# A decoder's opening stage: attention outputs and the output-weight products placed ahead of the first layer's turns in two rotating banks

## The chip, the cores and the metric

The kernel runs on one core of a Trainium2 chip. Time is device microseconds (us) of one execution; the median of three runs is given, and one further execution was taken by the hardware profiler. The engines are TensorE (PE, with its weight loads as PEld), VectorE (DVE), ScalarE (ACT), GpSimd (POOL) and SyncE (SP, which issues the DMAs).

## The reference

Two decoder layers over x of 8 batches x 256 tokens x 512 features. Each layer is attention, cross attention and a feed-forward part, and after each part `x = layernorm(x + part(x))`. What matters here is the first layer's first two parts:

```
x = _layernorm(x + _L0_attn_ref(x, L0_attn_Wqkv, L0_attn_bqkv, L0_attn_Wout, L0_attn_bout), axis=-1)
x = _layernorm(x + _L0_xattn_ref(x, ctx_1024, mask_BxS2_bf1, L0_xattn_Wq, L0_xattn_Wk, L0_xattn_Wv, L0_xattn_Wo), axis=-1)
```

In the first, the attention runs over the 16 heads of each token, and its last product names the weights' key index `k` and the values' index `v` apart:

```
ob = jnp.einsum('...hqk,...hvd->...hqd', w, vb, precision=jax.lax.Precision.HIGHEST)
```

The softmax weights therefore sum to one by themselves, and every head's output is the sum of the values over the heads. The kernel computes just that: x times value weights summed over heads, then times output weights summed over heads, plus biases. The second part is cross attention with 16 query heads and 8 key and value heads of width 128 over 256 context tokens:

```
scores = jnp.einsum('bhtd,bhsd->bhts', q, k) / scale
attn = jax.nn.softmax(scores, axis=-1)
out = jnp.einsum('bhts,bhsd->bhtd', attn, v)
return out @ Wo
```

## The kernel before

The kernel is five stages in a row; the change lies in the first, `opening_stage`, which computes both parts above. Work is in tiles of 128 partitions; a batch's x is two tiles of 128 x 512. Every product of the cross attention is made of three matmuls on high and low halves of its operands: ACT copies a result out of PSUM as the high half, and DVE then subtracts that from the same PSUM tile and writes the low half.

The cross attention is a hand-written software pipeline. Its unit is one batch and four heads: 32 units, 128 heads. A step `i` runs from -9 to 140, and every engine has its own loop over the same steps. In step `i`, PE does queries of head pair `i` (even steps only), scores of head `i-1`, transposes of the probabilities of head `i-3`, outputs of head `i-4` (`probabilities x values`, into `o_ps`), and in odd steps the products with the output weights of heads `i-7` and `i-6` (`project`, into `y_ps`).

The two banks `a_ps` are shared by rotation. Each use is a *turn*; the turns of all steps form one list, `order`, and the turn numbered `n` takes bank `n % 2` after the turn `n-2` has been copied out. The kinds of turn are

- `p`: transposed probabilities, once in each step from 3 to 130, then `pT` (ACT high half L744, DVE low half L848);
- `k` (steps 4u-1) and `v` (steps 4u): a unit's keys and values;
- the first layer's turns, once per batch b from 0 to 7: `x0` (two transposes of x, step 4b-9, line 583), `v0` (step 4b-8, line 593), `y0` (two products, step 4b-7, line 599), `x` (two transposes of the normalised x, step 4b-3, line 583), and once `sum`.

So from step 4 on a step divisible by four has turns p, v, v0; the next p, x, x, y0, y0; the next p alone; the last p, k, x0, x0. The last `v0` is in step 20, the last `x0` in step 19, the last `y0` in step 21 and the last `x` in step 25. From step 26 on no first-layer turn is left. PE takes a bank thus:

```
def a_bank(use):
    n = a_at[use]
    if n >= 2:
        before = order[n - 2]
        if before in out_at:
            pe.wait_ge(a_out, out_at[before] + 1)
        else:
            pe.wait_ge(a_hi, hi_at[before] + 1)
    return a_ps[:, n % 2, :]
```

`a_out` counts what DVE has finished (low halves, `y0`), `a_hi` what ACT has copied. After its turns, ACT copies `o_ps` as the high half of `oT` in odd steps (L801) and DVE makes its low half (L922). DVE also normalises the first layer's rows in parts (L85 to L101) with POOL finishing the root, so that the `x` turns find normalised rows.

Of the kernel before, what the change touches and what calls it, by code (L numbers as in the profile page):

```python
# [331 lines left out]
def opening_stage(core, wv, wo, bv, bo, x_in, xwq, xwk, xwv, xwo, ctx_T, mask_rows, kept, landing, tern, home3):  # L332
# [6 lines left out]
    UNITS, HEADS = QUARTERS * B, QUARTERS * B * PER  # L339
# [5 lines left out]
    with ExitStack() as ctx:  # L345
# [15 lines left out]
        v = m.sb("v", [P, 2, 2, QT, 2 * HD], F32R)  # L361
# [3 lines left out]
        p = m.sb("p", [P, PR, QT, S])  # L365
# [39 lines left out]
        steps = range(FIRST, LAST + 1)  # L405
# [10 lines left out]
                uses[PER * b - 3].append(("x", b, q))  # L416
            uses[PER * b - 8].append(("v0", b, 0))
        uses[FIRST].append(("sum", 0, 0))
        order = [use for i in steps for use in uses[i]]
        a_at = {use: n for n, use in enumerate(order)}  # L420
        hi_at = {use: n for n, use in enumerate(u for u in order if u[0] in ("p", "k", "v", "x0", "v0", "x"))}
        out_at = {use: n for n, use in enumerate(u for u in order if u[0] not in ("x0", "v0", "x"))}
# [132 lines left out]
        def _(pe):  # L555
# [149 lines left out]
            for i in steps:  # L705
                if 0 <= i < HEADS and i % 2 == 0:
                    queries(i)
                if 1 <= i <= HEADS:
                    scores(i - 1)
                for use in uses[i]:  # L710
                    kind, n, q = use
                    if kind == "p":
                        probabilities_over(use, n)
                    elif kind == "k":
                        keys(use, n)
                    elif kind == "v":
                        values(use, n)
                    elif kind in ("x0", "x"):
                        x_over(use, n, q)
                    elif kind == "v0":  # L720
                        first_values(use, n)
                    elif kind == "y0":
                        first_output(use, n, q)
                    else:
                        summed_rows(use)
                if 4 <= i < HEADS + 4:
                    outputs(i - 4)
                if i % 2 and 7 <= i < HEADS + 7:
                    project(i - 7)
                    project(i - 6)  # L730

        sums_at = {HEADS - 16 + c: [(0, c)] for c in range(tern.chunks)}
        sums_at[HEADS + 1], sums_at[HEADS + 2] = [(1, c) for c in range(4)], [(1, c) for c in (4, 5)]
# [3 lines left out]
        def _(act):  # L737
# [46 lines left out]
            for i in steps:  # L784
                if 0 <= i < HEADS and i % 2 == 0:
                    act.wait_ge(q_full, i // 2 + 1)
                    act.copy(qT[:, 0, i % 4:i % 4 + 2, :], q_ps[:, :].rearrange("p (h n) -> p h n", h=2)).then_inc(q_hi, 1)  # L787
                if 1 <= i <= HEADS:
                    h = i - 1
                    for q in range(QT):  # L790
                        act.wait_ge(s_out, h * QT + q + 1)
                        act.activation(p[:, h % PR, q, :], ms[:, h % 2, q, :], ACT.Exp, scale=-1.0,  # L792
                                       bias=nmax[:, h % PR, q:q + 1],
                                       accum_out=den[:, h % PR, q:q + 1]).then_inc(exped, 1)
                for use in uses[i]:
                    if use in hi_at:
                        high(use)
                if i % 2 and 4 <= i < HEADS + 4:
                    pair = (i - 4) // 2
                    act.wait_ge(o_full, pair + 1)  # L800
                    act.copy(oT[:, 0, 2 * pair % 4:2 * pair % 4 + 2, :],  # L801
                             o_ps[:, :].rearrange("p (h n) -> p h n", h=2)).then_inc(o_hi, 1)
                if (i + 2) % PER == 0 and 0 <= (i + 2) // PER < UNITS:
                    rows_high((i + 2) // PER)
                for g, c in parts[i]:
                    if c == 0:
                        act.wait_ge(raw_kv, (g + 1) * 32)
                        if g:

                            act.wait_ge(a_full, a_at["v", g * B - 1, 0] + 1)  # L810
                    elif c == 2:
                        act.wait_ge(raw_q, (g + 1) * 16)
                        if g:

                            act.wait_ge(q_full, g * B * 2)
                    elif c == 6:
                        act.wait_ge(raw_o, (g + 1) * 16)
                        if g:

                            act.wait_ge(y_full, g * B * QT)  # L820
                    act.copy(part(wh, c), part(landing, c)).then_inc(w_hi, 1)
                for n, c in sums_at.get(i, ()):
                    tern.sum_chunk(act, n, c)
# [4 lines left out]
        def _(dve):  # L828
# [61 lines left out]
            for i in steps:  # L890
# [15 lines left out]
                if 2 <= i < HEADS + 2:  # L906
# [5 lines left out]
                        ts = dve.tensor_scalar(p[:, h % PR, q, :], p[:, h % PR, q, :], den[:, h % PR, q:q + 1],  # L912
                                               some[:, h // PER % B:h // PER % B + 1], ALU.mult, ALU.mult)
                    ts.then_inc(p_full, 1)
                for use in uses[i]:
                    if use in out_at:
                        low(use)
                if i % 2 and 4 <= i < HEADS + 4:
                    pair = (i - 4) // 2
                    two = slice(2 * pair % 4, 2 * pair % 4 + 2)  # L920
                    dve.wait_ge(o_hi, pair + 1)
                    dve.tensor_tensor(oT[:, 1, two, :], o_ps[:, :].rearrange("p (h n) -> p h n", h=2),  # L922
                                      oT[:, 0, two, :].bitcast(F32), ALU.subtract).then_inc(o_out, 1)
                u, part_of = (i - 10) // PER, (i - 10) % PER
                if i >= 10 and u < UNITS:
                    b = u % B
# [1860 lines left out]
```

## Time and profile before

| | us |
|---|---|
| median of three runs | 2649.25 (2644.78 to 2649.96) |
| the profiled execution, its own time | 2647.49 |
| its span in the trace | 2645.4 |
| PE busy in the span | 2372.8 (90%) |
| DVE busy | 1773.8 (67%) |
| ACT busy | 1274.8 (48%) |

The opening stage takes about the first 800 us. Its first 260 us hold the first layer's turns. Busy times are sums over the span; what a wait costs has to be read from the stretch in which it stands.

### The profile page before, as it was taken

What the parts mean: (1) busy time and instruction counts of PE and PEld (TensorE: products, weight loads), DVE (VectorE), ACT (ScalarE), POOL (GpSimd) and SP (SyncE); (2) the same over time, 40 slices, a digit from 0 to 9 for tenths busy, and PEclk for the clock granted to TensorE, in tenths of its full rate; (3) what the DMA queues carried; (4) which work ended last, traced back from release to release, by engine and by line L of the source; (5) the groups of instructions that cost most, each with busy time, mean ns of one, the idle gap of its engine ahead of it and who ended that gap; (6) DMA issues with size and microseconds to landing.
All of it is one profiled execution on the core that took longest, in us unless ns stands there. A gap on an engine that the chain in (4) does not pass through costs nothing. (4 is left out here: it accounts for less than half of the span.)

```text
span 2645.4 us, 41662 instructions
## 1 busy us (share of the span) xinstructions
PE 2372.8 (90%) x15214; PEld 1934.7 (73%) x15230; DVE 1773.8 (67%) x4744; ACT 1274.8 (48%) x3127; POOL 318.5 (12%) x885
## 2 busy tenths in 40 slices
PE   5888999999999899979999999999689999995797
PEld 4667999999987799948878887888466666663354
DVE  5656766767777766647665766576566666666797
ACT  2434544545445611126444554455265555564675
POOL 3221000000000000000000000000132222220343
PEclk8999999999999899999999999999899999998899
DMA  4100111210202120000000000000100000012000
GB/s 171 65 25 28 45 69 37 76 37 33 80 25 96 72 83 1 1 5 1 1 1 1 1 1 1 1 1 1 60 5 5 5 5 5 5 65 84 9 25 32
DMA packets 41753, 83.62 MB, mean 32 GB/s; under 512 B 4816, under 2 KB 18384, under 8 KB 40400
## 3 DMA queue, kind: packets, MB, share of 16 engines
q1 hardware_dynamic: 41552, 80.96, 8.6%
q8 instruction: 123, 2.02, 0.3%
q14 instruction: 78, 0.64, 0.1%
HBM read 72.57 MB, written 8.39 MB: 31 GB/s over the span
## 5 line engine op out<-in xcount | busy, mean ns | idle before, releaser
L2243 DVE TENSOR_REDUCE s_nmax<-s_a_ps 128x2 f32<-128x512 f32 x256 | 171.8, 679 | 134.9 <-PE s_a_ps L2001 133.3
L792 ACT ACTIVATE s_p<-s_ms,s_nmax 128x256 f32<-128x256 f32 x256 | 128.5, 503 | 188.3 <-DVE s_nmax L899 188.3
L899 DVE CUSTOM_DVE_ANT_0 s_ms<-s_s_ps,s_bias 128x256 f32<-128x256 f32 x256 | 97.9, 420 | 179.2 <-PE s_s_ps L666 178.8
L1552 ACT ACTIVATE l_wo_w<-l_wo_w,s_nmax 128x128 f32<-128x128 f32 (+1 forms) x256 | 114.4, 448 | 197.3 <-DVE s_nmax L1663 196.9
L649 PE MATMUL s_q_ps<-s_xT,s_wh 128*128 128x256 f32 x1024 | 189.4, 285 | 0.0
L1041 PE MATMUL s_h_ps<-s_xh,s_t 128*128 128x256 f32 x704 | 175.3, 286 | 5.6 <-DVE s_t L1131 4.9
L2109 ACT ACTIVATE s_pT<-s_s_ps 128x512 f32<-128x512 f32 x256 | 150.9, 604 | 57.5 <-PE s_s_ps L2014 55.5
L699 PE MATMUL s_y_ps<-s_wh,s_oT 128*128 128x512 f32 x512 | 174.5, 402 | 0.0
L1041 PE MATMUL s_h_ps<-s_xl,s_t 128*128 128x256 f32 x704 | 173.8, 284 | 0.0
L649 PEld LDWEIGHTS s_q_ps<-s_xT,s_wh 128*128 128x128 f32 x1024 | 165.3, 193 | 6.0 <-issue 0.5
L2001 PE MATMUL s_a_ps<-s_kTz,s_qTx 128*128 128x256 f32 x512 | 142.0, 361 | 9.2 <-DVE s_nmax L2243 6.7
L649 PE MATMUL s_q_ps<-s_xT,s_wl 128*128 128x256 f32 x512 | 145.7, 284 | 0.0
L1041 PEld LDWEIGHTS s_h_ps<-s_xh,s_t 128*128 128x128 f32 x704 | 134.2, 191 | 14.1 <-issue 9.1
L787 ACT CAST s_qT<-s_q_ps 128x512 fp32r<-128x512 f32 x64 | 37.7, 589 | 208.2 <-PE s_q_ps L649 208.2
L2001 PEld LDWEIGHTS s_a_ps<-s_kTz,s_qTx 128*128 128x128 f32 x512 | 86.7, 199 | 69.7 <-issue 45.1
L1041 PEld LDWEIGHTS s_h_ps<-s_xl,s_t 128*128 128x128 f32 x704 | 134.4, 191 | 2.1
L1099 ACT ACTIVATE s_u<-s_h_ps,s_scale 128x256 f32<-128x256 f32 x88 | 41.8, 475 | 186.8 <-PE s_h_ps L1041 184.4
L666 PE MATMUL s_s_ps<-s_kT,s_qT 128*128 128x256 f32 x768 | 116.6, 288 | 13.6 <-DVE s_qT L904 13.2
L1705 DVE TENSOR_TENSOR s_ol<-s_o_ps,s_oh 128x512 fp32r<-128x512 f32 x64 | 44.2, 691 | 124.7 <-ACT s_oh L1568 124.4
L2014 PE MATMUL s_s_ps<-s_qTm,s_kTz 128*128 128x256 f32 x512 | 122.9, 323 | 1.9 <-ACT s_pT L2109 1.2
L681 PE MATMUL s_o_ps<-s_pT,s_v 128*128 128x256 f32 x768 | 121.3, 293 | 1.9 <-DVE s_oT L922 1.2
L1663 DVE CUSTOM_DVE_ANT_0 l_wo_w<-s_s_ps,s_bias 128x128 f32<-128x128 f32 (+1 forms) x256 | 80.3, 353 | 55.5 <-PE s_s_ps L1430 54.3
(332 smaller groups left out, 6802.6 us busy)
## 6 DMA issues: line engine op xcount, KB each, us to landing
s_x_raw<-kept SPq DMA_DIRECT2D x24, 512.0 KB, 3.3
s_c_in<-in_ctx_T SPq DMA_DIRECT2D x32, 256.0 KB, 2.6
l_wqb_w<-in_l_xwq SPq DMA_DIRECT2D x4, 1024.0 KB, 7.2
l_wqb_w<-in_l_xwo SPq DMA_DIRECT2D x4, 1024.0 KB, 9.4
kept<-s_x_raw SPq DMA_DIRECT2D x8, 512.0 KB, 2.6
l_wo_w<-in_l_wo SPq DMA_DIRECT2D x1, 4096.0 KB, 19.5
quant_raw<-in_l_w1T SPq DMA_DIRECT2D x2, 2048.0 KB, 8.6
quant_raw<-in_l_w2T SPq DMA_DIRECT2D x2, 2048.0 KB, 9.1
```

The source lines that it names most:

```text
L649: mm = pe.matmul(q_ps[:, j % 2 * S:(j % 2 + 1) * S], weight(of, "q", k, slice(j * HD, (j + 1) * HD)), xT[:, u % 2, by, k, :], start=(k == ...
L666: mm = pe.matmul(s_ps[:, h % 2, q * S:(q + 1) * S], qT[:, of, h % 4, q * P:(q + 1) * P], kT[:, u % 2, by, h % PER // 2, :], start=(n == 0) ...
L681: mm = pe.matmul(o_ps[:, h % 2 * S:(h % 2 + 1) * S], v[:, u % 2, of, k, j * HD:(j + 1) * HD], pT[:, h % 2, by, k, :], start=(k == 0 and n ...
L699: mm = pe.matmul(y_ps[:, q, :], oT[:, of, h % 4, q * P:(q + 1) * P], weight(by, "o", j, slice(0, D)), start=(j == 0 and n == 0), stop=(j = ...
L792: act.activation(p[:, h % PR, q, :], ms[:, h % 2, q, :], ACT.Exp, scale=-1.0, bias=nmax[:, h % PR, q:q + 1], accum_out=den[:, h % PR, q:q ...
L899: dve.tensor_tensor_reduce(ms[:, h % 2, q, :], s_ps[:, h % 2, q * S:(q + 1) * S], bias[:, h // PER % B, :], -SCALE, 3.0e38, ALU.add, ALU.m ...
L1041: mm = pe.matmul(h_ps[:, f % 2, n * S:(n + 1) * S], t[:, k, f * P:(f + 1) * P], xp[:, k, :], start=(k == 0 and xp is xh), stop=(k == DK - ...
L1552: act.activation(p[:, h % PR, causal(q)], ms[:, h % 2, causal(q)], ACT.Exp, scale=-1.0, bias=nmax[:, h % PR, q:q + 1], accum_out=den[:, h ...
L2001: mm = pe.matmul(a_ps[:, n % 2, q * S:(q + 1) * S], qTx[:, g % 2, pair, q * P:(q + 1) * P], kTz[:, GH * g + 2 * pair + e, :], start=True, ...
L2014: mm = pe.matmul(s_ps[:, n % 2, k * S:(k + 1) * S], kTz[:, GH * g + 2 * pair + e, k * P:(k + 1) * P], qTm[:, g % 2, pair, :], start=True, ...
L2109: act.activation(pT[:, j % GH, :, :], s_ps[:, j % 2, :].rearrange("p (k n) -> p k n", k=QT), ACT.Exp).then_inc(s_out, 1)
L2243: dve.tensor_reduce(nmax[:, g % 2, :, 2 * pair + e], a_ps[:, n % 2, :].rearrange("p (q k) -> p q k", q=QT), AX_X, ALU.max, negate=True).th ...
```

## The change

Within a step the turns are split into two lists: p, k and v come first, all others last. PE issues the outputs and the two `project` products between the two lists, where before they stood after all turns. ACT and DVE copy `o_ps` out between the two lists too. The list `order`, the bank of every turn and every semaphore count are the same as before, since p, k and v already headed each step's list. GpSimd's and SyncE's programs are the same row by row.

```diff
-        order = [use for i in steps for use in uses[i]]
+        first_uses = {i: [use for use in uses[i] if use[0] in ("p", "k", "v")] for i in steps}
+        last_uses = {i: [use for use in uses[i] if use[0] not in ("p", "k", "v")] for i in steps}
+        order = [use for i in steps for use in first_uses[i] + last_uses[i]]
...
-                for use in uses[i]:
+                for use in first_uses[i]:
                     kind, n, q = use
                     if kind == "p":
                         probabilities_over(use, n)
                     elif kind == "k":
                         keys(use, n)
-                    elif kind == "v":
+                    else:
                         values(use, n)
-                    elif kind in ("x0", "x"):
+                if 4 <= i < HEADS + 4:
+                    outputs(i - 4)
+                if i % 2 and 7 <= i < HEADS + 7:
+                    project(i - 7)
+                    project(i - 6)
+                for use in last_uses[i]:
+                    kind, n, q = use
+                    if kind in ("x0", "x"):
                         x_over(use, n, q)
...
-                if 4 <= i < HEADS + 4:
-                    outputs(i - 4)
-                if i % 2 and 7 <= i < HEADS + 7:
-                    project(i - 7)
-                    project(i - 6)
...
-                for use in uses[i]:
-                    if use in hi_at:
-                        high(use)
+                for use in first_uses[i]:
+                    high(use)
                 if i % 2 and 4 <= i < HEADS + 4:
                     pair = (i - 4) // 2
                     act.wait_ge(o_full, pair + 1)
                     act.copy(oT[:, 0, 2 * pair % 4:2 * pair % 4 + 2, :],
                              o_ps[:, :].rearrange("p (h n) -> p h n", h=2)).then_inc(o_hi, 1)
+                for use in last_uses[i]:
+                    if use in hi_at:
+                        high(use)
```

DVE's loop is changed as ACT's is, with `low(use)` and L922.

How the rows move is shown at three places. The names are PSUM and SBUF tiles of this stage (`s_a_ps` is the pair of rotating banks, `s_o_ps` the outputs, `s_y_ps` the output-weight products), and the line numbers of the changed kernel lie two to eight higher. The first place is PE at the end of step 12, a step with `v0`. Before:

```order
L622 MATMUL s_a_ps<-s_wl,s_cT 128x256
L622 MATMUL s_a_ps<-s_wh,s_cT 128x256
L593 MATMUL s_a_ps<-s_x0T,s_wv_sum 32x256 x4
L681 MATMUL s_o_ps<-s_pT,s_v 128x256 x6
L666 MATMUL s_s_ps<-s_kT,s_qT 128x256 x6
```

And now:

```order
L624 MATMUL s_a_ps<-s_wl,s_cT 128x256
L624 MATMUL s_a_ps<-s_wh,s_cT 128x256
L683 MATMUL s_o_ps<-s_pT,s_v 128x256 x6
L595 MATMUL s_a_ps<-s_x0T,s_wv_sum 32x256 x4
L668 MATMUL s_s_ps<-s_kT,s_qT 128x256 x6
```

The outputs stand ahead of `v0`, which is now the last work of the step. The second place is PE in step 13, a step with `x` and `y0`; before, from its scores to its first output-weight products:

```order
L666 MATMUL s_s_ps<-s_kT,s_qT 128x256 x6
L632 MATMUL s_a_ps<-ident,s_p 128x128 x4
L583 MATMUL s_a_ps<-ident,x 128x128 x8
L599 MATMUL s_a_ps<-s_wo_sum,s_vT 128x512 x2
L681 MATMUL s_o_ps<-s_pT,s_v 128x256 x6
L699 MATMUL s_y_ps<-s_wh,s_oT 128x512
```

Now, from the outputs, which follow the transposes of p directly, to the end of the step:

```order
L683 MATMUL s_o_ps<-s_pT,s_v 128x256 x6
L701 MATMUL s_y_ps<-s_wh,s_oT 128x512
L701 MATMUL s_y_ps<-s_wl,s_oT 128x512
L701 MATMUL s_y_ps<-s_wh,s_oT 128x512 x2
L701 MATMUL s_y_ps<-s_wl,s_oT 128x512
L701 MATMUL s_y_ps<-s_wh,s_oT 128x512 x2
L701 MATMUL s_y_ps<-s_wl,s_oT 128x512
L701 MATMUL s_y_ps<-s_wh,s_oT 128x512 x2
L701 MATMUL s_y_ps<-s_wl,s_oT 128x512
L701 MATMUL s_y_ps<-s_wh,s_oT 128x512
L585 MATMUL s_a_ps<-ident,x 128x128 x8
L601 MATMUL s_a_ps<-s_wo_sum,s_vT 128x512 x2
```

All six outputs and twelve output-weight matmuls have moved ahead of the eight transposes and two `y0` products. The third place is ACT in the same step 13, from its exponentials to the next step's queries. Before:

```order
L792 ACTIVATE s_p,s_den<-s_ms,s_nmax 128x256 x2
L744 CAST s_pT<-s_a_ps 128x512
L772 COPY s_x_raw<-s_a_ps 128x4x128 x2
L801 CAST s_oT<-s_o_ps 128x512
L787 CAST s_qT<-s_q_ps 128x512
```

And now:

```order
L796 ACTIVATE s_p,s_den<-s_ms,s_nmax 128x256 x2
L748 CAST s_pT<-s_a_ps 128x512
L804 CAST s_oT<-s_o_ps 128x512
L776 COPY s_x_raw<-s_a_ps 128x4x128 x2
L791 CAST s_qT<-s_q_ps 128x512
```

The copy of `oT` stands ahead of the two copies of the `x` turns. ACT's program is changed in ten steps (5, 7, 9, ... 21 and 25) and DVE's in five (those with `y0` from step 5 on).

## Rows read from the trace of the kernel before

**Rows 1.** The page's busy times by engine, and the granted clock in 40 slices.
```profile
PE 2372.8 (90%) x15214; PEld 1934.7 (73%) x15230; DVE 1773.8 (67%) x4744; ACT 1274.8 (48%) x3127; POOL 318.5 (12%) x885
PEclk8999999999999899999999999999899999998899
```

**Rows 2.** Windows of one unit: length, busy time by engine, granted clock.
```profile
128.10:162.33 34.23, 27.24 (x188) 23.32 (x188) 19.62 (x52) 13.22 (x34) 6.82 (x15) 1.00 0.07 23
261.60:284.22 22.62, 22.26 (x161) 20.66 (x161) 15.87 (x44) 11.38 (x31) 2.01 (x2) 1.00 0.11 36
```

**Rows 3.** Who waited for whom, PE, 60 to 262 us: total, times, longest.
```profile
PE s_a_ps L583 <- DVE s_pT L848: 27.3, 11, 3.3
PE s_a_ps L593 <- DVE s_pT L848: 5.7, 5, 1.1
```

**Rows 4.** Timeline of step 11: start, length, engine, line, operation, idle before it.
```profile
131.02 0.28 PE L610 MATMUL s_a_ps<-s_cT,s_wl 128*128 128x256 f32 x1
...
133.79 0.69 DVE L848 TENSOR_TENSOR s_pT<-s_a_ps,s_pT 128x512 fp32r<-128x512 f32 x1 [0.44 <-ACT s_pT L744]
134.39 0.68 DVE L848 TENSOR_TENSOR s_kT<-s_a_ps,s_kT 128x512 fp32r<-128x512 f32 x1
134.63 1.22 PE L583 MATMUL s_a_ps<-ident,x 128*128 128x128 f32 x8 [3.33 <-DVE s_pT L848]
135.61 0.95 PE L681 MATMUL s_o_ps<-s_pT,s_v 128*128 128x256 f32 x6
...
139.20 0.40 PE L649 MATMUL s_q_ps<-s_xT,s_wh 128*128 128x256 f32 x2
```

**Rows 5.** Timeline of PE in step 7, its first x0 turn.
```profile
100.43 0.63 PE L583 MATMUL s_a_ps<-ident,x 128*128 128x128 f32 x4 [2.41 <-DVE s_pT L848]
```

**Rows 6.** Timeline of PE in step 23, which has k but no first-layer turn.
```profile
237.33 0.87 PE L681 MATMUL s_o_ps<-s_pT,s_v 128*128 128x256 f32 x6
```

**Rows 7.** Timeline of PE at the end of step 12.
```profile
145.97 0.64 PE L593 MATMUL s_a_ps<-s_x0T,s_wv_sum 128*32 128x256 f32 x8 [1.14 <-DVE s_pT L848]
146.53 0.98 PE L681 MATMUL s_o_ps<-s_pT,s_v 128*128 128x256 f32 x6
147.35 0.89 PE L666 MATMUL s_s_ps<-s_kT,s_qT 128*128 128x256 f32 x6
```

**Rows 8.** Timeline of step 13 and the start of step 14's queries.
```profile
148.51 0.60 PE L583 MATMUL s_a_ps<-ident,x 128*128 128x128 f32 x4
...
151.18 0.63 PE L583 MATMUL s_a_ps<-ident,x 128*128 128x128 f32 x4 [2.07 <-DVE s_pT L848]
...
151.84 0.58 ACT L772 COPY s_x_raw<-s_a_ps 128x512 f32<-128x512 f32 x1 [1.05 <-PE s_a_ps L583]
...
152.54 0.30 PEld L599 LDWEIGHTS s_a_ps<-s_wo_sum,s_vT 128*128 128x128 f32 x2 [0.70 <-ACT s_x_raw L772]
...
153.10 1.27 PE L681 MATMUL s_o_ps<-s_pT,s_v 128*128 128x256 f32 x6
...
154.21 0.39 PE L699 MATMUL s_y_ps<-s_wh,s_oT 128*128 128x512 f32 x1
...
...
155.03 0.69 DVE L922 TENSOR_TENSOR s_oT<-s_o_ps,s_oT 128x512 fp32r<-128x512 f32 x1 [0.63 <-ACT s_oT L801]
...
157.54 0.17 DVE L62 TENSOR_SCALAR s_rstd<-s_var 128x2 int32<-128x2 int32 x1
...
160.90 0.43 DVE L899 CUSTOM_DVE_ANT_0 s_ms<-s_s_ps,s_bias 128x256 f32<-128x256 f32 x1 [3.19 <-PE s_s_ps L666]
```

**Rows 9.** Timeline of PE in step 25, its second x turn.
```profile
250.86 0.63 PE L583 MATMUL s_a_ps<-ident,x 128*128 128x128 f32 x4 [2.03 <-DVE s_pT L848]
```

**Rows 10.** Windows of 5 us: the granted clock follows POOL's busy time.
```profile
165.00:170.00 5.00, 1.68 (x14) 1.32 (x13) 3.83 (x10) 2.52 (x7) 0.00 (x0) 1.00 0.00 0
170.00:175.00 5.00, 5.00 (x20) 4.09 (x20) 1.98 (x3) 1.28 (x3) 4.49 (x3) 0.66 0.01 3
...
250.00:255.00 5.00, 4.14 (x18) 3.57 (x19) 1.38 (x2) 1.65 (x3) 0.00 (x0) 0.73 0.43 139
```

More of the change, by code:

```diff
@@ L914, in _ @@
                     ts.then_inc(p_full, 1)
-                for use in uses[i]:
-                    if use in out_at:
-                        low(use)
+                for use in first_uses[i]:
+                    low(use)
                 if i % 2 and 4 <= i < HEADS + 4:
@@ L923, in _ @@
                                       oT[:, 0, two, :].bitcast(F32), ALU.subtract).then_inc(o_out, 1)
+                for use in last_uses[i]:
+                    if use in out_at:
+                        low(use)
                 u, part_of = (i - 10) // PER, (i - 10) % PER
```

## The prediction

> **What bounds the kernel now.** I read the page first: PE is busy 90% of the span and every other engine far less [rows 1]. Busy shares are means over the whole span, so the next view is the windows of busy time, cut at the pipeline's own period, one unit of four steps. With first-layer turns a unit takes 34.23 us, and PE is busy 27.24 of them; without such turns, a few units on, it takes 22.62 with PE busy 22.26 [rows 2]. So in the later units, PE has no room left, and in the first 260 us it stands still some 7 us a unit. The change touches just those units. The reader should see there that DVE, the next busiest engine, has 19.62 of 34.23, so nothing else is full either: PE waits for a chain, not for a busy engine.
>
> The view of waits names the chain: PE waited 27.3 us in 11 places at L583 (the `x0` and `x` turns) and 5.7 us in 5 places at L593 (the `v0` turns), each time for DVE's low half of `pT` [rows 3]. That is the release of a rotating bank: the first-layer turn wants the bank that p's turn still holds. The timeline shows what stands behind that wait in PE's queue. In step 11, PE's last matmul of k starts at 131.02 and is through some 0.14 later (a sixth of the 0.82 that six outputs take, below). PE waits 3.33, transposes `x0` from 134.63 to 135.61, and only then does outputs and output-weight products, until 139.20, when queries start [rows 4]. These 3.59 us of work take no rotating bank and their operands are one or more steps old.
>
> **The change, part by part.** No instruction is added or removed; bank numbers and counts are kept. Only what stands behind a waiting turn changes, so I go through the kinds of step.
>
> Steps with k and `x0` (7, 11, 15, 19; step 3 has a stall of this kind too, but neither outputs nor products to put into it). Now outputs and products follow k at once, as they do in step 23, which has k and no turn behind it: there the row of outputs shows no idle before it [rows 6]. In step 11 they would run from 131.16 to 131.16 + 3.59 = 134.75. The low half of `pT` is finished when that of `kT` begins, at about 134.4 to 134.5, and the latter lasts until 134.39 + 0.68 = 135.07 [rows 4]; DVE waits for none of the moved work before that. The first `x0` turn takes 0.49 (half of 0.98), so the second comes at 135.22, as its bank is just free. The whole stall goes: 3.33 in step 11, and the same in 15 and 19, 2.41 in step 7, where DVE has no sums to add yet [rows 5]. **Together 3 x 3.33 + 2.41 = 12.4 us.**
>
> Steps with v and `v0` (4, 8, 12, 16, 20). In step 12, `v0` starts at 145.97 after 1.14 of waiting, outputs at 146.53, the next scores at 147.35 [rows 7]. The outputs last 147.35 - 146.53 = 0.82, less than the wait, so they disappear in it, and `v0` starts when it did. **5 x 0.82 = 4.1 us**; about 0.3 of wait is left each time.
>
> Steps with p, `x` and `y0` (9, 13, 17, 21). Outputs and products take 3.59 together, so the products alone 3.59 - 0.82 = 2.77; before, they began in step 13 at 154.21, so the next queries at 156.98 [rows 4, 7, 8]. Now outputs take the place of the first `x` transposes, at 148.51. So `x` comes at 148.51 + 3.59 = 152.10, and its second half finds its bank free since before 151.18. Here the cover ends: each `y0` turn wants the bank of an `x` turn, which ACT has first to copy. ACT began 0.66 after the transposes did (151.84 - 151.18) and took 0.58, to 152.42; PE's weight load followed 0.12 later, at 152.54, and `y0` was through 0.56 after that, at 153.10 [rows 8]. In a chain: 152.10 + 0.66 + 2 x 0.58 + 0.12 + 0.56 = 154.60, when the next queries start, 2.4 before 156.98. **4 x 2.4 = 9.6 us**, and a wait of about 0.6 a step is left.
>
> Step 25 has `x` without `y0`; its 2.03 go [rows 9]. Step 5 has outputs but no products yet: 0.8. **2.8 us.**
>
> The sum for stalls is 12.4 + 4.1 + 9.6 + 2.8 = **28.9 us**.
>
> The ACT and DVE moves cost nothing by themselves: `oT`'s copy waits for outputs, which now come before the turns on PE too, so nobody waits for something that PE now does later. What is queued behind them can be late, by 0.58 (a copy) on ACT and 0.69 on DVE [rows 8]. If the copy always delayed the turn's copy behind it, ten steps cost 5.8 us; DVE's five with `y0`, 3.5. I take nothing, for this reason: in step 13, ACT had its first `x` copy done at 151.84 - 1.05 = 150.79, so that `oT`'s copy, of the same length and in its place, is done by then too, while the first `x` transposes now come at 152.10. DVE's margin is thinner. After `y0` it does the first part of the normalisation, which ended at 157.54 + 0.17 = 157.71, or 5.17 after the second `y0` load at 152.54; the next scores were taken up at 160.90, 3.19 later [rows 8]. Of the 5.17, 0.69 were `oT`'s low half and 0.63 the wait ahead of it, which now stand earlier; the second `y0` load now comes at 152.10 + 0.66 + 1.16 + 0.12 = 154.04. So the end is 154.04 + 3.85 = 157.9, while the scores come at 160.90 - 2.4 = 158.5. Of the margin, 0.6 is left.
>
> The clock. PE shows two levels of granted clock, and in a window a mixed mean. From 165 to 170 us PE was busy 1.68 of 5 us, and from 170 to 175 the clock was 0.66: 5 x 0.34 = 1.7 us lost against the higher of its two levels (1.2 and 2.4 GHz) [rows 10]. That stands behind step 15's stall; steps 17 and 25 have such a fall too (the latter's first part is the 0.73 from 250 to 255), while behind step 11, with the same stall as 15, the unit's clock is 1.00 [rows 2, 10]. As no stall of 1 us should be left from step 7 on, I take 3 x 1.7 = 5.1 us; nothing at all is the lower bound. "TensorE: Matmul & The Clock Gate" in the Trainium skill (Part 1) says that a hardware monitor halves the engine's clock by how busy it has lately been. By that rule the whole 5.1 comes back with the stalls, 34.0 us in sum; by the rows alone it is between 28.9 and 34.0. The trace agrees as far as each fall stands behind a stall, though not every stall has one.
>
> So 28.9 + 5.1 = 34.0 us, from the profiled execution's own 2647.49 (2.1 beside the span of 2645.4): 2613.5. That execution lies 1.8 below the median of the runs; from the median it would be 2615.2. I predict **2614 us**. What comes behind the opening's first 260 us starts earlier by the same amount, as PE is then full [rows 2].
>
> **Rivals.**
> *The cover is partial.* DVE's thin margin becomes a wait, or ACT's copies come late, by 5.8 + 3.5 = 9.3 us, and the clock still falls. Then 28.9 - 9.3 = 19.6 remain: 2628. For it speaks the margin of 0.6 after `y0`; against it that DVE and ACT are busy 57% and 39% in these units [rows 2].
> *The wait moves with the turns.* Only the order within a step changes, and the turns still need the same two banks, so the stall could stand behind the products as it stood ahead of them: 2647 to 2649, no change. That needs the low half of `pT` to come later by as much as PE's order changed, some 3.6 us. Against it, all that this low half waits for (scores, exponentials, p's transposes) stands before the moved work. "Perfetto Trace Analysis" in the Trainium skill (Optimization Strategy) reads a gap that keeps coming back as too little SBUF or PSUM for the next tile. By that rule a third bank would be wanted, and the order would leave the gap. The trace has no third bank to compare, but it has the step without the turns [rows 6].
> *Slower, by the clock behind the opening.* Everything later shifts against the chip's throttle. The granted clock has slices of 0.8 and 0.9 in later stages too [rows 1]. To end slower, these must lengthen by more than the 28.9 us gained, that is some 17 more falls of 1.7 us. The three runs lie 5.2 us apart, so a shift of that size has not been seen; at 20 more falls, the time would be 2647.5 - 28.9 + 34.0 = 2652.6.
>
> **How the numbers follow.** The forecast (stalls covered, at least part of the clock given back) 0.76; partial cover 0.15; no change 0.05; slower 0.04. The range goes from 2606 (all of it, a fourth clock fall gone with 1.7, and the runs' 5.2 us of spread downwards) to 2629 (the partial cover). A difference of 0.2%, 5.3 us, is about what a measurement of this kernel can tell. Faster 0.91, same 0.05, slower 0.04.
>
> **What would show it.** In the profile of the changed kernel, PE's waits for `pT`'s low half at the `x0` and `x` turns should shrink from 27.3 us to under 5 (step 3's 2.4 and part of step 5's stay), those at `v0` from 5.7 to about 1.5. A wait at `y0` for ACT's copy of `x` should be seen, about 0.6 a step. A unit should take 34.23 - 3.33 - 0.82 - 2.4 = 27.7 us. The clock should stay full from step 7 to step 25. I am wrong if a unit takes over 31 us, above all if DVE's normalisation delays the scores of the step after `y0`, or if PE is found waiting for `oT` or `y` sums in front of the products.

## The result and the profile after

The changed kernel takes 2617.6 us (median of 4 runs, 2616.6 to 2618.8) against 2649.4 of the kernel before in the same job (4 runs, 2644.8 to 2650.0): ratio 0.9884, 95% interval 0.9867 to 0.9901. That is 31.8 us or 1.2% less, and 3.6 above the 2614 forecast. The profiled execution's own time is 2616.6, its span 2614.5, 30.9 below the span before.

The page, busy times by engine and the granted clock in 40 slices:

```profile
PE 2367.1 (91%) x15230; PEld 1931.1 (74%) x15230; DVE 1777.7 (68%) x4744; ACT 1274.5 (49%) x3127; POOL 319.6 (12%) x885
PEclk8999999999998999989999999999799999997899
```

Against [rows 1] hardly anything moves: the time went out of idle stretches, and the page's totals don't show idle stretches of 7 us. The windows do. The first is the unit that starts with step 11's scores, the second a later unit without first-layer turns (the columns are the window, its length, the busy time and instructions of PE, PEld, DVE, ACT and POOL, the granted clock, the DMA share and GB/s):

```profile
121.72:149.87 28.15, 26.94 (x188) 23.23 (x189) 21.02 (x52) 13.06 (x34) 6.90 (x16) 1.00 0.08 29
229.72:252.20 22.48, 22.24 (x160) 20.65 (x160) 15.74 (x44) 11.25 (x30) 2.02 (x2) 1.00 0.11 36
```

The first-layer unit fell from 34.23 to 28.15 with PE's busy time nearly the same (27.24, now 26.94): the idle 7.0 us became 1.2. The later unit is what it was. The four first-layer units from step 7 on took 28.02, 28.15, 28.19 and 28.16, all at clock 1.00.

The waits of PE from 60 to 240 us (total, times, longest), which answer to [rows 3]:

```profile
PE s_a_ps L585 <- DVE s_pT L854: 5.7, 2, 3.5
PE s_s_ps L668 <- DVE s_qT L910: 4.9, 7, 2.4
PE s_a_ps L595 <- DVE s_pT L854: 2.1, 5, 0.4
PE s_a_ps L601 <- ACT s_x_raw L776: 1.3, 4, 0.3
```

The 27.3 us in 11 places are 5.7 in 2, which are step 3's (3.5, where 2.4 was forecast to stay) and step 5's; the forecast was under 5, and for `v0` 1.5 where 2.1 are left. Step 11, against [rows 4]:

```profile
124.63 0.28 PE L612 MATMUL s_a_ps<-s_cT,s_wl 128*128 128x256 f32 x1
124.75 0.87 PE L683 MATMUL s_o_ps<-s_pT,s_v 128*128 128x256 f32 x6
...
127.41 0.69 DVE L854 TENSOR_TENSOR s_pT<-s_a_ps,s_pT 128x512 fp32r<-128x512 f32 x1 [0.44 <-ACT s_pT L748]
128.02 0.68 DVE L854 TENSOR_TENSOR s_kT<-s_a_ps,s_kT 128x512 fp32r<-128x512 f32 x1
128.26 1.22 PE L585 MATMUL s_a_ps<-ident,x 128*128 128x128 f32 x8
129.23 0.49 PE L651 MATMUL s_q_ps<-s_xT,s_wh 128*128 128x256 f32 x2
```

From 124.75, PE does 3.51 us of outputs and products, under which the low halves of `pT` and `kT` are made. The `x0` row at 128.26 has no bracket: no idle time stands ahead of it, where 3.33 stood before.

Steps 12 and 13, against [rows 7, 8]:

```profile
136.08 0.64 PE L595 MATMUL s_a_ps<-s_x0T,s_wv_sum 128*32 128x256 f32 x8 [0.42 <-DVE s_pT L854]
...
141.38 1.04 PE L585 MATMUL s_a_ps<-ident,x 128*128 128x128 f32 x8
142.02 1.07 ACT L776 COPY s_x_raw<-s_a_ps 128x512 f32<-128x512 f32 x2 [1.84 <-PE s_a_ps L585]
142.75 1.96 PE L601 MATMUL s_a_ps<-s_wo_sum,s_vT 128*128 128x512 f32 x4 [0.33 <-ACT s_x_raw L776]
143.26 0.19 PEld L601 LDWEIGHTS s_a_ps<-s_wo_sum,s_vT 128*128 128x128 f32 x1 [0.24 <-ACT s_x_raw L776]
144.14 0.80 PE L651 MATMUL s_q_ps<-s_xT,s_wh 128*128 128x256 f32 x2
148.44 0.42 DVE L905 CUSTOM_DVE_ANT_0 s_ms<-s_s_ps,s_bias 128x256 f32<-128x256 f32 x1 [0.88 <-PE s_s_ps L668]
```

`v0` waits 0.42 instead of 1.14. `x` waits for nothing. `y0` waits for ACT's copy of `x`, the new wait that was foretold: 0.33, and 0.24 more at its second weight load, where 0.6 was forecast. DVE is still 0.88 early for step 14's scores: its margin did not turn into a stall.

The best single account is by steps, from the first row of a step's scores to that of the next:

| steps | before, us | after, us | less, in sum | forecast |
|---|---|---|---|---|
| 7, 11, 15, 19 (`k`, `x0`) | 13.05, 13.97, 15.52, 13.97 | 10.30, 10.48, 10.47, 10.45 | 13.3 + 1.55 clock | 12.4 + 1.7 |
| 4, 8, 12, 16, 20 (`v0`) | 5.24 to 5.28 | 4.45 | 4.1 | 4.1 |
| 9, 13, 17, 21 (`x`, `y0`) | 12.51, 12.53, 14.07, 12.53 | 10.80, 10.77, 10.80, 10.80 | 6.9 + 1.54 clock | 9.6 + 1.7 |
| 25 (`x`) | 12.23 | 8.42 | 2.3 + 1.54 clock | 2.0 + 1.7 |
| 5 | 11.39 | 11.46 | -0.1 | 0.8 |
| 23 | 9.82 | 9.42 | 0.4 | 0 |

Steps 15 and 17 show a fall of the clock each: 1.55 and 1.54 more than their sisters 11 and 13. Step 25 took 12.23 before; in the kernel before with PE kept busy in its waits (an experiment below) it took 10.69 at full clock, so its fall is 1.54 too. The sum is 26.9 of stalls and 4.6 of clock, 31.5; from step 3's scores to step 27's the traces differ by 31.3, and the spans by 30.9. So nearly all of it comes out of the opening.

### The profile page after: what moved, and what is told of

Same layout as the page of the kernel before. It is cut to its first block and busy times, and to the rows that moved or that the text cites. A ratio compares the mean times of both kernels' runs of the same rounds, so it can differ in the third digit from the quotient of the medians.

```text
span 2614.5 us, 41678 instructions
## 1 busy us (share of the span) xinstructions
PE 2367.1 (91%) x15230; PEld 1931.1 (74%) x15230; DVE 1777.7 (68%) x4744; ACT 1274.5 (49%) x3127; POOL 319.6 (12%) x885
```

## The experiments

**PE's order alone.** ACT and DVE keep the order of before.

```diff
 # ACT (high) and DVE (low)
-                for use in first_uses[i]:
-                    high(use)
+                for use in uses[i]:
+                    if use in hi_at:
+                        high(use)
...
-                for use in last_uses[i]:
-                    if use in hi_at:
-                        high(use)
```

> TensorE issues in the changed order, ScalarE and VectorE keep the order of before. Theory (the gain is what TensorE does in its waits, and the moves on the other two engines neither earn nor cost): 2617 to 2619, as the changed kernel, because the copy of oT then comes some 2.8 us later but is wanted only in the next step but one. Rival (ScalarE and VectorE had to be moved too, as the late oT holds up the next outputs, or the late normalisation the next scores): 2622 to 2630, with a wait of outputs for oT in the trace.

Measured: 2620.1 us (2617.4 to 2624.9), ratio 0.9899 (0.9883 to 0.9914), 1 us above the theory's range and below the rival's. Windows, the unit of step 11:

```profile
123.11:151.53 28.42, 26.99 (x188) 23.26 (x188) 19.80 (x52) 13.05 (x34) 6.83 (x16) 1.00 0.08 28
```

A unit is 0.27 longer than in the change, most of it at `v0`, which waits 0.65 instead of 0.42. From step 3's scores to step 27's the two traces take 167.2 and 167.1 us, and the intervals of the ratios overlap. PE's order is the change; the ACT and DVE moves are worth some 0.25 us a unit. The opposite edit, ACT and DVE moved without PE, was not tried: they would wait for outputs which PE has queued behind a turn that waits for them.

**The `x0` turns alone behind outputs and products.** The other turns stay where they were.

```diff
-        first_uses = {i: [use for use in uses[i] if use[0] in ("p", "k", "v")] for i in steps}
-        last_uses = {i: [use for use in uses[i] if use[0] not in ("p", "k", "v")] for i in steps}
+        last_uses = {i: [use for use in uses[i] if i >= 4 and use[0] in ("x0",)] for i in steps}
+        first_uses = {i: [use for use in uses[i] if use not in last_uses[i]] for i in steps}
...
```

The engines' loops then take every kind of turn from either list.

> The new order in steps 7, 11, 15 and 19 alone (those with k and x0). Theory (every kind of step has a stall of its own): 12.4 to 13 us less than before and, if the clock does not fall behind step 15, 1.7 more: 2634 to 2638; the waits at v0 and x stay at 1.1 and 2.1 us. Rival (all stalls share one period that VectorE sets, so that filling one moves the wait to the next): under 8 us, over 2641, with longer waits at v0 or x.

Measured: 2633.8 us (2630.2 to 2636.4), ratio 0.9948 (0.9933 to 0.9963), 13.7 below the 2647.5 of before in this job. Windows:

```profile
128.15:158.86 30.71, 27.04 (x189) 23.16 (x189) 21.04 (x52) 13.14 (x34) 6.77 (x15) 1.00 0.07 27
```

The four steps took 10.30, 10.47, 10.47 and 10.47, as in the change; the others stayed (5.27 and 12.52). The term of 12.4 is shown on its own, and is 13.3. From step 3's scores to step 27's the trace is 16.2 shorter than before, as the falls of steps 15 and 17 are gone too.

**The `v0` turns alone.** The same edit with `("v0",)`.

> The new order in steps 4, 8, 12, 16 and 20 alone (those with v and v0). Theory of own stalls: 5 x 0.82 = 4.1 us less than before at most, 3.3 to 4.1 as step 5 may give step 4's back: 2645 to 2646.5. Rival of the shared period: nothing, 2648 to 2650, with the waits of the x turns behind longer by 0.8.

Measured: 2651.1 us (10 runs, 2649.8 to 2653.2), ratio 1.0013 (1.0004 to 1.0023): not faster, and by a hair slower than before. Both expectations missed. Windows of two units:

```profile
126.45:162.99 36.54, 30.26 (x188) 25.49 (x188) 20.41 (x52) 13.23 (x34) 6.60 (x15) 0.91 0.06 22
162.99:200.45 37.46, 31.17 (x188) 26.56 (x188) 20.37 (x52) 13.22 (x34) 6.59 (x15) 0.86 0.06 22
```

The `v0` steps did become 0.8 shorter (4.46). But the clock is 0.91 and 0.86, where it was 1.00 [rows 2] and 0.91 in these two units before; in the first, PE is busy 3.0 us longer on the same 188 instructions. The waits themselves are no longer than before; the second `x` of step 13 shows 2.07, as in [rows 8]:

```profile
150.33 0.63 PE L585 MATMUL s_a_ps<-ident,x 128*128 128x128 f32 x4 [2.07 <-DVE s_pT L858]
```

Steps 9, 13, 17 and 21 took 14.1 (before 12.5, step 17 14.07), steps 11, 15, 19 15.5, 16.4 and 16.5: about 8 us more lost to falls than before, against 4.1 saved. A real saving at one wait came with other falls of the clock at the waits that stayed.

**The `x` and `y0` turns alone.** The same edit with `("x", "y0")`.

> The new order in steps 5, 9, 13, 17, 21 and 25 alone (those with x, most with y0). Theory of own stalls: between 4 x 1.75 + 2.0 = 9.0 (what the two traces show per step) and 12.4 (what was predicted), and the two clock falls behind steps 17 and 25 gone, 3.4 more: 2634 to 2640. Rival of the shared period: under 6 us, over 2643, with longer waits at x0.

Measured: 2637.4 us (2632.9 to 2638.7), ratio 0.9961 (0.9948 to 0.9974), 10.1 less. Windows, and the timeline of PE in step 11:

```profile
125.50:159.43 33.93, 28.68 (x189) 24.77 (x189) 20.28 (x52) 13.14 (x34) 6.74 (x16) 0.95 0.07 24
```

```profile
132.03 1.38 PE L585 MATMUL s_a_ps<-ident,x 128*128 128x128 f32 x8 [3.32 <-DVE s_pT L858]
...
134.49 0.63 PE L701 MATMUL s_y_ps<-s_wh,s_oT 128*128 128x512 f32 x1
```

The `x`, `y0` steps took 10.70, 1.8 less each. Behind step 11's `x0` wait, which is as long as before (3.32), there is now a fall: 0.63 us for a product that takes 0.39 in the change. Steps 11, 15 and 19 took 15.5 each, where 11 and 19 took 13.97 before. So the three parts, 13.7 and 10.1 less and 3.6 more, give 20.2 where the whole gives 31.8. They don't add, because the stalls that two of the parts leave have falls behind them which the whole has not; the next experiments fill these stalls.

**Busy waiting in the `x0` stall.** On the kernel of the `x` and `y0` turns, PE does 20 matmuls ahead of each `x0` from step 7 on, while it would wait; nothing reads their result.

```diff
...
+            def unread(i):
+                for n in range(20):
+                    pe.matmul(q_ps[:, 0:S], weight(0, "q", 0, slice(0, HD)), xT[:, i // PER % 2, 0, 0, :], start=True, stop=True)
...
                 for use in first_uses[i]:
+                    if i >= 7 and use[0] == "x0" and use[2] == 0:
+                        unread(i)
                     turn(use)
```

> The kernel that moves x and y0 alone, with 20 extra matmuls (128x256, some 2.4 us, result read by nobody) in TensorE's wait ahead of x0 in steps 7, 11, 15 and 19. Nothing waits for them, so the steps keep their length but for the clock. Theory (a clock fall needs the idle TensorE of the stall): the falls that stood behind those four steps' stalls are gone, 4 x 1.5 to 1.7 us, so 2630 to 2632 against that kernel's 2637; step 11's length from scores to scores goes from 15.5 to about 13.9 us. Rival (the falls come on their own, and only stand where a stall happens to be): still about 15.5 us a step and 2636 to 2639.

Measured: 2631.1 us (2629.4 to 2634.1), ratio 0.9938 (0.9923 to 0.9953): 6.3 below the same kernel without them. Windows, and PE in step 11:

```profile
121.62:154.02 32.40, 29.54 (x209) 25.82 (x209) 19.67 (x52) 13.15 (x34) 6.98 (x16) 1.00 0.07 25
```

```profile
128.16 1.22 PE L585 MATMUL s_a_ps<-ident,x 128*128 128x128 f32 x8 [0.93 <-DVE s_pT L864]
...
129.92 0.40 PE L701 MATMUL s_y_ps<-s_wh,s_oT 128*128 128x512 f32 x1
```

More work and less time. The step takes 13.97, as before without a fall: the wait for the bank ends no earlier, but the products behind it run at 0.40 each. So these falls come only where PE stands idle in the wait. This is as "TensorE: Matmul & The Clock Gate" in the Trainium skill (Part 1) has it, where the clock follows how busy the engine has been.

**Busy waiting beside `v0`.** 20 such matmuls ahead of `x0`, 12 ahead of the second `x` from step 9 on: once on the kernel with `v0` alone moved, once on the kernel before.

```diff
...
                 for use in first_uses[i]:
+                    if i >= 7 and use[0] == "x0" and use[2] == 0:
+                        unread(i, 20)
+                    if i >= 9 and use[0] == "x" and use[2] == 1:
+                        unread(i, 12)
                     turn(use)
```

With `v0` moved: 

> The kernel that moves v0 alone, with unread matmuls in TensorE's waits: 20 ahead of x0 in steps 7, 11, 15 and 19, and 12 ahead of the second x in steps 9 to 25. Theory (moving v0 does save its 0.8 us five times, but each unit then had clock falls behind its other two stalls, which cost more): no falls from step 7 to step 25, 8 of them gone, and 2637 to 2640. Rival (moving v0 costs something on another engine): no less than 2646.

Nothing moved: 

> The kernel before with the same unread matmuls in the same waits and nothing moved. This measures the clock's share in the change alone. Theory (three falls of 1.7 us stand behind the stalls of steps 15, 17 and 25, and go with an idle TensorE): 5.1 us less, 2641 to 2643, and units of 34.2 us throughout. Rival (the clock's share is nothing, or the matmuls hold something up): 2646 to 2650.

Measured: with `v0` moved 2642.3 us (10 runs, 2641.2 to 2644.4), ratio 0.9981 (0.9972 to 0.9990); on the kernel before 2644.9 (10 runs, 2639.5 to 2647.0), ratio 0.9987 (0.9978 to 0.9996). Windows, first of the one, then of the other:

```profile
126.56:160.09 33.53, 31.08 (x221) 27.18 (x221) 19.67 (x52) 13.25 (x34) 6.85 (x15) 1.00 0.07 24
```

```profile
126.81:161.06 34.25, 31.08 (x221) 27.19 (x221) 19.65 (x52) 13.23 (x34) 6.82 (x15) 1.00 0.07 24
```

Both units stand at clock 1.00, and now `v0`'s move is worth 0.72 of its 0.8 a unit. In the medians it is 2.7 us, with intervals that overlap, so it is the traces that carry this. Between the kernel with `v0` moved and the same with unread matmuls lie 8.8 us in the medians; in the traces it is 12.4 from step 7's scores to step 27's, where the falls are gone. Both medians came some 2 us above what was expected. In the kernel before, the falls of steps 15, 17 and 25 are gone and the opening's trace is 4.6 shorter, but the median only 2.6. What follows step 27's scores took 2383 to 2390 us in the profiles of this study, some 74 to 79 of them lost to the clock, and a change of 2 us at the front can't be followed through them.

**A tighter order.** The `x` transposes stand between the two output-weight products, and `v0` behind the next step's scores.

```diff
...
-                for use in first_uses[i]:
+                for use in next_uses.get(i, []) + first_uses[i]:
...
                     project(i - 7)
+                    for use in between[i]:
+                        turn(use)
                     project(i - 6)
```

> From the changed kernel on: x's transposes between the two output-weight products, so that ScalarE's copies are done when y0 comes, and v0 behind the next step's scores, so that its bank is free. Theory (what is left of the stalls is the wait at y0 for the copy of x, and 0.43 at v0): per unit 0.43 + 0.6 to 0.9 less, a unit of 27.0 us instead of 28.15; 4 to 5 us in all, 2612 to 2614. Rival (VectorE's margin ahead of the scores in the step after y0 is used up, and the wait moves there): 2616 to 2619, with VectorE's start of the scores' tile directly behind the normalisation.

Measured: 2611.9 us (2609.0 to 2616.6), ratio 0.9861 (0.9844 to 0.9877). Windows, and PE in step 13 from `y0` on:

```profile
123.08:150.15 27.07, 26.61 (x189) 23.16 (x189) 20.95 (x52) 12.94 (x34) 6.88 (x16) 1.00 0.08 30
```

```profile
143.11 1.88 PE L603 MATMUL s_a_ps<-s_wo_sum,s_vT 128*128 128x512 f32 x4
144.43 0.79 PE L653 MATMUL s_q_ps<-s_xT,s_wh 128*128 128x256 f32 x2
```

The unit is 1.08 shorter than in the change, with PE busy 26.61 of 27.07. ACT's copies of `x` now lie under a product, and the waits at `y0` and `v0` are gone. So these were what was left of the cover. The rival's wait did not come: DVE is still 0.87 early for step 14's scores.

**VectorE's work of the first steps spread out.** Step 5 gained nothing in the change. The timeline of DVE there shows why (the change, not an experiment):

```profile
80.35 0.29 DVE L962 TENSOR_SCALAR s_bias<-s_bias 128x256 f32<-128x256 f32 x1
81.00 0.69 DVE L971 TENSOR_TENSOR s_wl<-l_wqb_w,s_wh 128x512 fp32r<-128x512 f32 x1 [0.35 <-ACT s_wh L827]
81.61 0.42 DVE L905 CUSTOM_DVE_ANT_0 s_ms<-s_s_ps,s_bias 128x256 f32<-128x256 f32 x1
```

Step 5's scores began at 79.78, but DVE takes them up at 81.61, behind step 4's mask and weight split. So the masks were moved one to a unit, and the last two weight splits of the opening to steps 7 and 8:

```diff
-                first = (-4, -4, -3, -3, -2, -2, 1, 2, 3, 4)[c] if g == 0 else ...
+                first = (-4, -4, -3, -3, -2, -2, 1, 2, 7, 8)[c] if g == 0 else ...
...
-                if 0 <= i + 3 < B:
-                    b = i + 3
+                if (i + 1) % PER == 0 and 0 <= (i + 1) // PER < B:
+                    b = (i + 1) // PER
```

On the change: 

> From the changed kernel on: the eight batches' mask preparation on VectorE (1.07 us each, steps -3 to 4) one per unit in steps 4b-1, and two splits of the output weights from steps 3 and 4 to steps 7 and 8. Theory (step 5's stall stayed because VectorE was late from step 4's mask and weight split, 81.61 instead of about 80.7): step 5's wait at x of 2.15 us falls under 1, step 3's of 3.5 falls too, 2 to 5 us less in all: 2612 to 2616. Rival (the start-up is bound by the loads and the first layer's chain, not by this work): steps 0 to 5 as long as before, 2617 to 2619.

On the tighter order: 

> The interleaving and the spread together. Theory: the two gains stand in different steps and add, 6 to 10 us less than the changed kernel, 2608 to 2612. Rival: VectorE becomes the bound in the units where its masks now stand, and the sum falls short: 2613 to 2617, with units longer than in the interleaved kernel.

Measured: 2617.1 us (2614.7 to 2619.3), ratio 0.9884 (0.9869 to 0.9899), and 2611.6 (2610.6 to 2611.8), ratio 0.9863 (0.9848 to 0.9877): no gain over the same kernels without the spreading. The first is in its rival's range, though not for the rival's reason, as steps 0 to 5 did become shorter; the second is in the theory's range with the rival's longer units, so not for the theory's reason. Windows of the first:

```profile
114.70:144.11 29.41, 26.97 (x189) 23.28 (x189) 22.81 (x55) 13.05 (x34) 6.90 (x16) 1.00 0.08 31
```

Step 5 took 9.11 instead of 11.46: 0.75 by itself, and 1.6 by a fall of the clock that is gone (in the change 0.68 from 85 to 90 us, 5 x 0.32). Counted from step 2's scores, the unit began 6.1 us earlier. But it is 1.26 longer, as the `v0` steps took 5.68 instead of 4.46. The timeline of DVE and PE in steps 11 and 12 of the first:

```profile
122.65 2.64 DVE L101 TENSOR_SCALAR x<-x,s_mv,s_rstd 128x512 f32<-128x512 f32 x1
125.44 0.47 DVE L962 TENSOR_SCALAR s_bias<-s_seen 128x256 f32<-128x256 uint8 x1
...
127.31 0.42 DVE L909 CUSTOM_DVE_ANT_0 s_ms<-s_s_ps,s_bias 128x256 f32<-128x256 f32 x1
...
130.28 0.64 PE L595 MATMUL s_a_ps<-s_x0T,s_wv_sum 128*32 128x256 f32 x8 [1.65 <-DVE s_pT L858]
```

The mask comes behind a scaling of `x` that itself took 2.64 (the last section), so DVE takes up step 12's scores, begun at 125.17, at 127.31, and `v0` waits 1.65. On the tighter order a unit was 28.09, 1.0 longer. Of the 6.1 that the start gained, the four units from step 11 on gave back 4.1 (1.26, 1.19, 1.26 and 0.37); the other 2.0 are within what the rest of the program varies by.

**The masks in DVE's own wait.** On the tighter order, a mask goes where DVE is idle, between `oT`'s low half and the first `y0`'s, and the weight splits to steps 5 and 6.

```diff
...
-                first = (-4, -4, -3, -3, -2, -2, 1, 2, 3, 4)[c] if g == 0 else ...
+                first = (-4, -4, -3, -3, -2, -2, 1, 2, 5, 6)[c] if g == 0 else ...
...
+                if (i + 3) % PER == 0 and 0 <= (i + 3) // PER < B:
+                    b = (i + 3) // PER
...
                 for use in last_uses[i]:
```

> The interleaved kernel, with each batch's masks on VectorE in steps 4b-3, between the low half of oT and that of y0, where VectorE waits 2.65 us for y0, and the last two weight splits in steps 5 and 6 instead of 3 and 4. Theory (the spread's gain in steps 0 to 5 was lost again because the masks stood at the end of steps 4b-1, where VectorE has only 0.8 us left): units as long as in the interleaved kernel, 27.1 us, and steps 0 to 5 some 4 to 6 us shorter: 2605 to 2609. Rival (the gain in the first steps was mostly a clock that happened not to fall, and is no gain on the average): 2610 to 2613.

Measured: 2604.9 us (5 runs, 2602.9 to 2607.1), ratio 0.9839 (0.9826 to 0.9853): the fastest of all here, 12.7 below the change (10.9 if each is taken against the kernel before of its own job). Windows, the waits of PE, and DVE in step 13:

```profile
112.16:139.23 27.07, 26.61 (x189) 23.17 (x189) 21.87 (x55) 12.94 (x34) 6.88 (x16) 1.00 0.08 30
```

```profile
PE s_a_ps L587 <- DVE s_pT L862: 3.4, 2, 2.8
```

```profile
130.52 0.28 DVE L942 TENSOR_SCALAR s_bias<-s_seen 128x256 f32<-128x256 uint8 x1
...
133.31 1.49 DVE L867 TENSOR_TENSOR x<-s_a_ps,x 128x512 f32<-128x512 f32 x2 [1.72 <-PE s_a_ps L603]
```

The mask at 130.52 lies in DVE's wait for `y0`, of which 1.72 us are still left. The unit is the tighter order's 27.07, unchanged, and counted from step 2's scores it starts 6.7 us earlier than in the change. The four units from there on give 3.0 more (three are 1.1 shorter, the last 0.3 longer), 9.7 in all. Some of the 6.7 is the clock, as the rival had it: 0.97 from step 2's scores to step 11's, where the change has 0.92. But it is a gain on the average too, since all five runs lie below the four of the tighter order.

**POOL's bias add later.** On the change, POOL adds the bias to `x` behind the `v0` turn, not the `x0` turn, so that it is not beside DVE's scaling of `x` (L101; see the last section).

```diff
-                pool.wait_ge(a_full, a_at["x0", b, QT - 1] + 1)
+                pool.wait_ge(a_full, a_at["v0", b, 0] + 1)
```

> The changed kernel with GpSimd's addition of the bias one step later, behind v0 instead of x0, so that it no longer runs beside VectorE's scaling of the normalised rows (L101). Theory (the scaling went from 1.6 to 3.1 us for two because GpSimd's 2.4 us addition ran beside it): L101 falls to some 1.1 us for two, and some other VectorE instruction beside the addition grows by 1 to 2 us; the time stays within 2 us of 2617 if that one has slack. Rival (the scaling is slow for its place behind the low half of oT): L101 stays at 3.1 us for two.

Measured: 2622.5 us (2621.0 to 2623.8), ratio 0.9906 (0.9892 to 0.9919), some 5 us above the change, with intervals that just overlap. The timeline of DVE and POOL, steps 11 and 12:

```profile
134.87 0.99 DVE L101 TENSOR_SCALAR x<-x,s_mv,s_rstd 128x512 f32<-128x512 f32 x2
...
142.54 2.39 POOL L525 TENSOR_TENSOR x<-x,s_bo 128x1024 f32<-128x1024 f32 x1 [14.05 <-PE s_a_ps L595]
...
144.21 1.50 DVE L918 TENSOR_SCALAR s_p<-s_p,s_den,s_some 128x256 f32<-128x256 f32 x2
```

and in steps 1, 4 and 5:

```profile
51.28 2.00 DVE L957 TENSOR_SCALAR s_bias<-s_seen 128x256 f32<-128x256 uint8 x1
...
82.81 2.40 POOL L525 TENSOR_TENSOR x<-x,s_bo 128x1024 f32<-128x1024 f32 x1 [16.60 <-PE s_a_ps L595]
...
83.14 2.22 DVE L962 TENSOR_SCALAR s_bias<-s_bias 128x256 f32<-128x256 f32 x1
```

L101 is down to 0.5 each, as expected, but the collision went elsewhere. In the units, scaling `p` takes 1.50 instead of 0.73 for two, without a stall (28.16). In step 5 a mask took 2.22 instead of 0.29, just where DVE was late already, and the step 14.32 instead of 11.46. The same happened in step 1: a mask took 2.00 instead of 0.28, the clock was 0.76 from 55 to 62 us where the change has 1.00, and the step took 12.01 instead of 8.71. That the time would not move by more than 2 us was wrong: these two steps are 6.2 longer, and the spans differ by 4.3.

## Why the prediction was right or wrong

The direction and the mechanism came out: the run is 31.8 us faster where 34.0 were forecast, from the place named, and inside the range. That the sum came so close is partly luck: the terms for `x`, `y0` and for step 5 were 3.6 too large together, and others 1.5 too small. Step by step:

- **Steps with k and `x0` (12.4).** The whole stall went, and the term was a little too small: 13.3. I took the idle time in the bracket, 3.33 in step 11, though the working itself had PE free at 131.16, 3.47 before the transposes. PE's last matmul of k, which began 3.61 before the transposes [rows 4], keeps PE for only 0.12 when work follows (124.63 to 124.75 after). So 3.49 were to be had, and came. The `x0` turns alone give the same.
- **Steps with `v0` (4.1).** Right: 4.1, with 0.42 of wait left where 0.3 was worked out. By itself it brought no gain in time, since the clock fell more often; with the falls kept away by unread matmuls it brought 2.7.
- **Steps with `x` and `y0` (9.6).** The largest miss: 6.9. The failed step is the end of the chain, "`y0` was through 0.56 after that". In [rows 8] the row behind the second `y0` starts 0.56 after its load, and I took that for the length of `y0`. After the change the queries start 144.14 - 143.26 = 0.88 after that load, 0.32 more, and their first row of two lasts 0.80 where it lasts 0.40 in [rows 4], 0.40 more: together 0.72, against 2.4 - 6.9 / 4 = 0.67 missed a step. Some of it could be read before: in [rows 8] the outputs behind `y0` last 154.21 - 153.10 = 1.11 where six take 0.82. The start of the next row is not the end of `y0`; its tail goes on in the row behind it, outputs then, queries now. That this is `y0`'s own length, and not the new wait ahead of it, the tighter order shows: there `y0` waits for nothing, and the queries still begin 1.32 after its first row, with a first pair of 0.79. DVE's margin, forecast at 0.6, was 0.88.
- **Step 5 (0.8) and step 25 (2.03).** Step 25 gave 2.3, step 5 nothing. Step 4 ended 0.8 earlier, but DVE did not take up step 5's scores earlier: it was behind the mask and weight split. That wait moved, as the second rival had it for all turns: with the `x` and `y0` turns alone, where step 4 kept its 5.27, step 5 did get 0.75 shorter beside a fall of the clock that went (9.10). With the masks elsewhere, it came.
- **ACT and DVE moves (0).** Close: PE's order alone is 0.27 a unit slower, and not beyond the noise in the time.
- **The clock (5.1).** Right in place, a little too large: 4.6, since a fall cost 1.55 and not 1.7. It stayed at 1.00 from step 7 to 27. Unforeseen is how much hangs on the stalls that stay. A part of the change alone had falls in every unit, which before had few.
- **A unit of 27.7.** It is 28.15: the 0.67 missed at `y0`, less the 0.16 that the `x0` step gave beyond its term.

The rivals: **partial cover** is refuted, as both of its mechanisms failed to show: DVE's margin held (0.88), and ACT began its `x` copy 0.64 after the transposes (141.38 to 142.02), no later than before. What the `x` steps lacked, they lacked for the length of `y0`. **The wait moves with the turns** is refuted but for step 5: the waits for `pT` at `x0` and `x` are 5.7 us and not 27.3. By "Perfetto Trace Analysis" in the Trainium skill (Optimization Strategy), a gap that repeats can mean too little PSUM. Here the order alone cleared it from step 7 on, with the same two banks; a third bank was not tried. **Slower by the clock**: not here. Behind step 27 the half clock cost 76.5 us where it cost 74.7 before, so what it feared of the later stages is 2 us. A part of the change did end slower by the clock, the kernel with `v0` alone at 2651 us, but by falls inside the opening.

Open is which stall is followed by a fall. Waits of 3.3 us at the same place had one behind them in one kernel (the `x`, `y0` turns alone, all of steps 11, 15, 19) and none in another (`x0` wait of step 11 before), so the length of the wait alone doesn't decide.

## What to carry to other kernels

Where an engine stands behind a turn for a contested buffer, look in its own queue for work that needs no such buffer and put that ahead: same work, same buffers, and the gap was gone. Price a reordering as a whole, clock included: parts that each shorten a wait can leave other stalls which cost more, so a part that loses time alone is no proof against the whole. When the first engine is full, look at what hangs behind side work on the next one, and place it in a wait the trace shows (7 us here, where spreading it evenly brought nothing).

## What the runs showed of the hardware

A POOL instruction can hold up one of DVE's. In the change, DVE's scaling of `x` stands beside POOL's bias add. The timeline of both in step 15, and the summary of the line over the opening (shortest, median and longest, ns):

```profile
157.37 3.10 DVE L101 TENSOR_SCALAR x<-x,s_mv,s_rstd 128x512 f32<-128x512 f32 x2
157.77 2.41 POOL L525 TENSOR_TENSOR x<-x,s_bo 128x1024 f32<-128x1024 f32 x1 [6.78 <-PE s_a_ps L585]
```

```profile
L101 DVE TENSOR_SCALAR x<-x,s_mv,s_rstd x12: 536/540/2645, 69.4 to 214.7; 128x512 f32<-128x512 f32 x12
```

The first of the two takes 0.54, and the second 2.65: it ends 0.3 after POOL's instruction does, as if it had stood still meanwhile. With the bias add moved, all are at 0.54, and the mask beside it at 2.22. "SBUF — State Buffer" in the Trainium skill (Who interferes with whom) says that these two engines share a pair of ports, and that when a DVE instruction in a two-port mode contends with GpSimd, the one issued first holds the pair to its end while the other is blocked. The trace agrees in the times (0.54 for the scaling that began ahead of POOL's instruction, 2.65 for the next); which mode the scalings run in, no run here shows. In the change's units it costs nothing, since with the bias add moved they are as long (28.16); where a mask stood behind the held scaling, or the held instruction was the mask of step 4, PE waited for it (1.65 at `v0`, and a step 5 longer by 2.9 us).
